# Gated cross attention: batch 0's probability rows turned in two ways, its work reordered, and PSUM banks reassigned

### Which function is being tuned?

```python
memory_proj = jnp.einsum('bme,de->bmd', memory, W_mem)
scores = jnp.einsum('bnd,bmd->bnm', hidden_states, memory_proj) / jnp.sqrt(jnp.float32(D))
attn = jax.nn.softmax(scores, axis=-1)
memory_context = jnp.einsum('bnm,bmd->bnd', attn, memory_proj)
gate_input = jnp.concatenate([hidden_states, memory_context], axis=-1)
gate = jax.nn.sigmoid(jnp.einsum('bnf,df->bnd', gate_input, W_gate) + b_gate)
fused = hidden_states + gate * memory_context
return _rmsnorm(fused, norm_w)
```

### What was edited?

Batch 0's tiles 0 and 1 are turned by VectorE blocks and the DRAM round trip, tiles 2 and 3 still by TensorE. The x gate of tile 3 and x W(1) come ahead of attention(0). The tiles of batches 0 and 1 take the `work` banks in order, and x W loops over k outside and over the halves e inside, for every batch. Sync, ScalarE and VectorE follow in their order of work.

```diff
-        tile_bank = [work[2], work[3], work[0], work[1]]
+        tile_banks = [work, work] + [work[2:4] + work[0:2]] * (B - 2)
...
-        context_bank = [work[2], work[3], work[0], work[1]]
...
             load_ctxt(1)
+            load_ctx(1)
+            store_blocks(0, 0)
+            load_moved(0, 0)
             sp.dma_start(bias[:, :], b_gate.partition_broadcast(P)).then_inc(bias_loaded, 16)
             load_rows(0)
             sp.dma_start(normw[:, :], norm_w.partition_broadcast(P)).then_inc(normw_loaded, 16)
-            load_ctx(1)
...
             xt_first_parts(1, range(KD))
-            for n in range(TN):
-                pt_first_part_from_bank(n)
+            ctxt_first_parts(1)
             act.wait_ge(wmt_loaded, 16)
...
-            ctxt_first_parts(1)
+            for n in range(PAIR, TN):
+                pt_first_part_from_bank(n)
+            for n in range(PAIR):
+                pt_first_part(0, n)
+            for e in range(KE):
+                xw_first_part(1, e)
...
             for b in range(B - 1):
                 c_first_parts(b)
                 ctx_first_parts(b + 1)
-                xw_first_part(b + 1, 0)
+                if b > 0:
+                    xw_first_part(b + 1, 0)
                 if b + 2 < B:
                     xt_first_parts(b + 2, range(3))
-                xw_first_part(b + 1, 1)
+                if b > 0:
+                    xw_first_part(b + 1, 1)
...
             def xw(b):
-                pe.wait_ge(xt_ready, KD * (b + 1))
-                if b > 1:
+                if b == 1:
+                    pe.wait_ge(exp_done, 2)
+                else:
                     pe.wait_ge(v_done, TN * (b - 1))
-                for e in range(KE):
-                    for k in range(KD):
+                for k in range(KD):
+                    pe.wait_ge(xt_ready, KD * b + k + 1)
+                    for e in range(KE):
                         last = xw_part(b, e, k)
-                    last.then_inc(xw_done, 1)
+                        if k == KD - 1:
+                            last.then_inc(xw_done, 1)
...
             def scores(b, n, e):
                 ns = slice(n * P, (n + 1) * P)
+                bank = tile_banks[b][n]
                 if n == 0:
                     pe.wait_ge(xw_ready, KE * b + e + 1)
                     pe.wait_ge(ctxt_ready, KE * b + e + 1)
-                if n < 2 and e == 0 and b > 0:
-                    pe.wait_ge(ct_ready, KE * (b - 1) + n + 1)
-                if n == TN - 1 and e == 0:
+                if bank in ct_bank and e == 0 and b > 0:
+                    pe.wait_ge(ct_ready, KE * (b - 1) + ct_bank.index(bank) + 1)
+                if bank is xw_bank[1] and e == 0:
                     pe.wait_ge(xw_ready, KE * (b + 1))
...
             def attend_ctx(b):
                 if b > 0:
-                    pe.wait_ge(v_done, TN * (b - 1) + 2)
+                    pe.wait_ge(v_done, TN * b)
...
             gate_x(0, 2)
+            gate_x(0, 3)
             pe.wait_ge(ident_done, 1)
-            for n in range(TN):
+            for n in range(PAIR, TN):
                 transposes(0, n)
-            gate_x(0, 3)
+            xw(1)
             attend_ctx(0)

             for b in range(B - 1):
-                xw(b + 1)
+                if b > 0:
+                    xw(b + 1)
                 all_scores(b + 1)
...
             row_max(0, 3)
+            flip(0, 0)
             normalise(0, 1)
+            flip(0, 1)
             normalise(0, 2)
             normalise(0, 3)
             wgm_remainder(1)
-            for n in range(TN):
-                pt_remainder_from_bank(n)
...
+            for n in range(PAIR, TN):
+                pt_remainder_from_bank(n)
+            for n in range(PAIR):
+                pt_remainder(0, n)
+            for e in range(KE):
+                xw_remainder(1, e)
...
             for b in range(B - 1):
                 for e in range(KE):
                     ct_remainder(b, e)
-                for e in range(KE):
-                    xw_remainder(b + 1, e)
+                if b > 0:
+                    for e in range(KE):
+                        xw_remainder(b + 1, e)
```

More of the change, by code:

```diff
@@ L227, in load_rows, with trips @@
                 sp.dma_start(rows[:, :, :], x[b].rearrange("(t p) d -> p t d", p=P)).then_inc(x_loaded, 16)
+            def trips(b, h):
+                return b if h == 0 else b - 1
             def store_blocks(b, h):
-                sp.wait_ge(flip_done, TN * (b - 1) + PAIR * (h + 1))
-                if b > 1:
-                    sp.wait_ge(moved_loaded[h], 16 * (b - 1))
+                sp.wait_ge(flip_done, PAIR if b == 0 else TN * b - PAIR + PAIR * (h + 1))
+                if trips(b, h) > 0:
+                    sp.wait_ge(moved_loaded[h], 16 * trips(b, h))
                 for q in range(QN):
@@ L238, in load_moved @@
             def load_moved(b, h):
-                sp.wait_ge(blocks_stored[h], 16 * QN * b)
-                sp.wait_ge(pt_ready, TN * b)
+                sp.wait_ge(blocks_stored[h], 16 * QN * (trips(b, h) + 1))
+                if b > 0:
+                    sp.wait_ge(pt_ready, TN * b)
                 sp.dma_start(moved[:, h].rearrange("p q t s i -> p (q t s i)"),
@@ L440, in exponentials @@
                 act.wait_ge(max_done, TN * b + n + 1)
-                nc.scalar.activation(prob[:, n, :], tile_bank[n][:, :], ACT.Exp, bias=neg_max[:, n:n + 1],
+                nc.scalar.activation(prob[:, n, :], tile_banks[b][n][:, :], ACT.Exp, bias=neg_max[:, n:n + 1],
                                      accum_out=row_sum[:, n:n + 1]).then_inc(exp_done, 1)
             def pt_first_part_from_bank(n):
-                act.wait_ge(pt_done, n + 1)
+                act.wait_ge(pt_done, n - PAIR + 1)
                 nc.scalar.activation(pt_hi[:, :, n * P:(n + 1) * P],
-                                     tile_bank[n][:, :].rearrange("p (m j) -> p m j", j=P), ACT.Copy)\
+                                     tile_banks[0][n][:, :].rearrange("p (m j) -> p m j", j=P), ACT.Copy)\
                     .then_inc(pt_hi_done, 1)
             def pt_first_part(b, n):
-                act.wait_ge(moved_loaded[n // PAIR], 16 * b)
+                act.wait_ge(moved_loaded[n // PAIR], 16 * (b + 1 if n < PAIR else b))
                 nc.scalar.activation(in_tile_order(pt_hi, n), moved[:, n // PAIR, :, n % PAIR], ACT.Copy)\
@@ L605, in scores @@
                     pe.wait_ge(ctxt_ready, KE * b + e + 1)
-                if n < 2 and e == 0 and b > 0:
-                    pe.wait_ge(ct_ready, KE * (b - 1) + n + 1)
-                if n == TN - 1 and e == 0:
+                if bank in ct_bank and e == 0 and b > 0:
+                    pe.wait_ge(ct_ready, KE * (b - 1) + ct_bank.index(bank) + 1)
+                if bank is xw_bank[1] and e == 0:
                     pe.wait_ge(xw_ready, KE * (b + 1))
-                last = product(tile_bank[n][:, :], xw_hi[:, e, ns], xw_lo[:, e, ns],
+                last = product(bank[:, :], xw_hi[:, e, ns], xw_lo[:, e, ns],
                                ctxt_hi[:, e, :], ctxt_lo[:, e, :], e == 0, e == KE - 1)
@@ L626, in transposes @@
                     ms = slice(m * P, (m + 1) * P)
-                    last = nc.tensor.transpose(tile_bank[n][:, ms], prob[:, n, ms], ident[:, :])
+                    last = nc.tensor.transpose(tile_banks[b][n][:, ms], prob[:, n, ms], ident[:, :])
                 last.then_inc(pt_done, 1)
@@ L667, in context @@
                     pe.wait_ge(exp_done, TN * (b + 1) + n + 1)
-                last = product(context_bank[n][:, :], ct_hi[:, e, ns], ct_lo[:, e, ns],
+                last = product(tile_banks[b + 1][n][:, :], ct_hi[:, e, ns], ct_lo[:, e, ns],
                                wmt_hi[:, e, :], wmt_lo[:, e, :], e == 0, e == KE - 1)
@@ L759, in row_max @@
                 dve.wait_ge(scores_done, TN * b + n + 1)
-                nc.vector.tensor_reduce(neg_max[:, n:n + 1], tile_bank[n][:, :], AX.X, ALU.max, negate=True)\
+                nc.vector.tensor_reduce(neg_max[:, n:n + 1], tile_banks[b][n][:, :], AX.X, ALU.max, negate=True)\
                     .then_inc(max_done, 1)
@@ L783, in gated_context @@
                 nc.vector.scalar_tensor_tensor(out=v[:, n % 2, cols], in0=z[:, n % 2, cols], scalar=1.0,
-                                               in1=(last_context_bank if b == B - 1 else context_bank)[i][:, cols], op0=ALU.add, op1=ALU.mult)\
+                                               in1=(last_context_bank if b == B - 1 else tile_banks[b + 1])[i][:, cols], op0=ALU.add, op1=ALU.mult)\
                     .then_inc(v_done, 1)
@@ L814, in flip @@
                 dve.wait_ge(prob_ready, TN * b + n + 1)
-                if b > 1:
-                    dve.wait_ge(blocks_stored[h], 16 * QN * (b - 1))
+                before = b if h == 0 else b - 1
+                if before > 0:
+                    dve.wait_ge(blocks_stored[h], 16 * QN * before)
```

(6 more changed lines are left out.)

### What did one profiled run look like?

The page is one execution under the profiler, slowest core; times in us unless marked ns, Lnnn a source line. Parts: engine busy times, 40 slices in busy tenths (PEclk is TensorE's granted clock), DMA queues, the critical chain, the costliest instruction groups (busy, mean ns, idle before and its releaser), DMA issues.

```text
span 171.9 us, 2085 instructions
## 1 busy us (share of the span) xinstructions
PE 164.6 (96%) x728; PEld 134.3 (78%) x728; DVE 97.3 (57%) x171; ACT 78.2 (45%) x165; POOL 71.6 (42%) x80
## 2 busy tenths in 40 slices
PE   7999999999999999999999999999999999999950
PEld 2688888888888888888888888888888888888850
DVE  0687475623269969111379969011289878025782
ACT  2577746833742278014741477015160573114542
POOL 1000911972950298703940498505000593003941
PEclk9999999999999999999999999999999999999997
DMA  2999898063316864390302865430004766610033
GB/s 89 327 374 409 293 236 350 0 244 122 121 37 254 217 231 154 103 332 28 122 0 69 214 208 205 161 126 0 0 0 108 180 205 244 180 64 0 6 134 110
DMA packets 12923, 26.88 MB, mean 156 GB/s; under 512 B 1264, under 2 KB 5104, under 8 KB 12528
## 3 DMA queue, kind: packets, MB, share of 16 engines
q1 hardware_dynamic: 12768, 26.61, 46.9%
q10 hardware_dynamic: 144, 0.13, 0.2%
HBM read 19.40 MB, written 7.34 MB: 156 GB/s over the span
## 4 chain that ended last, share of the span: by engine, by line
PE 91%; POOL 3%; DVE 1%; issue 1%; ACT 1%; POOLq 0%; DVEq 0%; ACTq 0%
PE work L534 15%; PE work L532 15%; PE work L533 15%; PE gate L534 12%; PE gate L532 12%; PE gate L533 12%; PE gate L685 3%; POOL rows L321 1%; PE work L551 1%; PE gate L568 1%; PE work L556 1%; PE gate L572 1%; PE gate L577 1%; PE work L561 1%; PE work L627 1%
## 5 line engine op out<-in xcount | busy, mean ns | idle before, releaser
L321 POOL TENSOR_TENSOR rows<-v,rows 128x512 f32<-128x512 f32 x12 | 15.5, 1294 | 47.5 <-DVE v L783 47.4
L733 DVE TENSOR_TENSOR ct_lo<-work,ct_hi 128x512 fp32r<-128x512 f32 x8 | 5.5, 692 | 30.3 <-ACT ct_hi L458 30.3
L532 PE MATMUL gate<-wg_hi,xt_hi 128*128 128x512 f32 x56 | 21.9, 391 | 0.0
L534 PE MATMUL gate<-wg_hi,xt_lo 128*128 128x512 f32 x56 | 21.8, 389 | 0.0
L533 PE MATMUL gate<-wg_lo,xt_hi 128*128 128x512 f32 x56 | 21.8, 389 | 0.0
L303 POOL TENSOR_TENSOR ctxt_lo<-ctxt_raw,ctxt_hi 128x512 fp32r<-128x512 f32 x8 | 13.8, 1750 | 17.1 <-ACT ctxt_hi L395 17.1
L458 ACT ACTIVATE ct_hi<-work 128x512 fp32r<-128x512 f32 x8 | 4.8, 598 | 33.2 <-PE work L534 33.2
L418 ACT ACTIVATE z<-z 128x512 f32<-128x512 f32 (+1 forms) x17 | 10.0, 601 | 19.8 <-DVE z L775 19.8
L303 POOL TENSOR_TENSOR ctx_lo<-ctx_raw,ctx_hi 128x512 fp32r<-128x512 f32 x8 | 10.1, 1289 | 20.5 <-ACT ctx_hi L404 20.5
L303 POOL TENSOR_TENSOR xt_lo<-xt_raw,xt_hi 128x512 fp32r<-128x512 f32 x12 | 15.2, 1298 | 7.2 <-ACT xt_hi L413 7.0
L441 ACT ACTIVATE prob<-work,neg_max 128x512 f32<-128x512 f32 x16 | 11.0, 689 | 12.7 <-DVE neg_max L760 12.7
(11 more groups left out here) (95 smaller groups left out, 391.2 us busy)
## 6 DMA issues: line engine op xcount, KB each, us to landing
rows<-x_dram SPq DMA_DIRECT2D x4, 1024.0 KB, 5.6
out_dram<-rows SPq DMA_DIRECT2D x15, 256.0 KB, 2.1
xt_raw<-x_t_dram SPq DMA_DIRECT2D x3, 1024.0 KB, 4.8
blocks<-raw_then_blocks SPq DMA_DIRECT2D x24, 128.0 KB, 2.3
raw_then_blocks<-blocks SPq DMA_DIRECT2D x6, 512.0 KB, 4.3
ctxt_raw<-ctx_t_dram SPq DMA_DIRECT2D x4, 512.0 KB, 4.1
ctx_raw<-ctx_dram SPq DMA_DIRECT2D x4, 512.0 KB, 5.8
xt_raw<-x_t_dram SPq DMA_DIRECT2D x4, 256.0 KB, 5.3
```

Of the source, the lines that this page charges most:

```text
L321: nc.gpsimd.tensor_tensor(rows[:, n, cols], v[:, n % 2, cols], rows[:, n, cols], ALU.add)\
L532: nc.tensor.matmul(bank, w_hi, m_hi, start=start, stop=False)
L534: return nc.tensor.matmul(bank, w_lo, m_hi, start=False, stop=stop)
L733: nc.vector.tensor_tensor(lo, whole, hi.bitcast(F32), ALU.subtract).then_inc(done, 1)
```

### What were the times without the change?

| what | before |
|---|---|
| time, median of 3 runs | 174.0 us (173.86 to 174.09) |
| profiled execution: its own time | 174.01 us |
| profiled execution: span | 171.9 us |
| TensorE matmul (PE) busy | 164.6 us, 96% |
| VectorE (DVE) busy | 97.3 us, 57% |
| ScalarE (ACT) busy | 78.2 us, 45% |
| GpSimd (POOL) busy | 71.6 us, 42% |
| chain that ended last | PE 91%; POOL 3%; DVE 1%; issue 1%; ACT 1% |
| mean granted TensorE clock | 0.994 |

### What did the forecast say?

The prediction took TensorE to bound the kernel from the warm-up to its last product. Its sum was 174.0 - 0.87 (transposes) + 1.85 (x W) = 175.0 us, between 174.2 and 176.2; slower by over 0.2% had chance 0.80.

### Did it help?

New time over old: 1.0114, so slower.

The changed kernel takes 175.65 us (median of 5 runs, 175.19 to 176.58) against 173.92 us for the kernel before (173.68 to 174.09): a ratio of 1.0114, 95% interval 1.0094 to 1.0134. It is 1.7 us slower; 1.0 us was forecast. The span of the profiled execution grew from 171.9 to 173.4 us.

A forecast was written before the change was run, and what follows sets the result against it.

The forecast's parts named there:

- The transposes removed: Batch 0 on TensorE: eight of sixteen transposes, which took 1.75 us, stay, so 0.87 us leaves the path.
- The waits before the scores: x W of batches 2 and 3: TensorE waits about 0.86 us each time for the remainder of half 0.
- The late second half: Batch 2: ScalarE's three copies of 1.66 us between the halves make the second about 0.1 us too late.
- The round trip fits: Batch 0, tiles 0 and 1: load ends at 36 to 37 us, copies and remainders about 2 us later, attention near 39.6.
- together about 1.85 us are added: Sum for x W of batches 2 and 3: two TensorE waits of about 0.86 us and a second half 0.1 us late.

### Why was the prediction right in direction and too small?

**Main cause.** The kernel became slower because x W of batches 2 and 3 now alternates its two halves. Half 0 is finished only four matmul slots (0.91 us) before the scores that need it, while copying its first part and making its remainder takes until 1.80 us after its last product has begun. TensorE, which has no other idle time there, loses 1.05 and 1.03 us in the two batches. Undoing this alone in the changed kernel gave 173.04 us against 173.85 before, and both stretches from x W to the scores went back to 10.88 us. Doing it alone in the kernel before gave 175.95 us, 2.1 us more. With the distance raised to seven slots the stretches lost 0.37 and 0.36 us: the price follows the distance, and alternating as such showed no price of its own.

**What the trace and the skill say together.** In batch 2 the scores' first matmul started 0.89 us behind its slot; by the profile TensorE was idle for 0.74 us of that. The Trainium skill, page "TensorE: Matmul & The Clock Gate", section "Step-by-step: what each phase is for", says that only weight loads are pulled ahead while matmuls stay in program order. The traces agree: in the wait no later matmul was run. Nor did a weight load go ahead of this wait: the one of the first score started together with its matmul, at 83.97 us, where in the kernel before it started 0.23 us ahead of it.

**The transposes removed: right.** Eight fewer transposes were to give 0.87 us. They took 1.75 us for sixteen and 0.87 us for eight; x W(2) began at 78.56 us before and at 77.64 after, 0.92 us sooner, of which 0.05 us were there already at the scores of batch 0.

**The waits before the scores: the mechanism right, the size a little small.** Forecast were 0.86 us for each of two batches and 0.1 us for the second half, called 1.85 us together though these terms make 1.82; measured were 1.05 + 1.03 = 2.08 us. The wait itself came nearly as worked out (0.89 us). What was left out is the restart: after the wait the first matmul lasted 0.50 us instead of 0.39, the second started 0.34 us after it, not 0.23, and with some slower slots 0.14 to 0.16 us went in each batch. The late second half did not come about: its remainder ended at 85.96 us, and the first score that needs it started at 86.15. Most of these 0.19 us are the restart's, so the forecast was not far off there: the restart covered this wait.

**The round trip fits: right, and in part by luck.** It was forecast that the trip would end at 36 to 37 us, its copies and remainders about 2 us later, and so tiles 0 and 1 would be ready before the attention at 39.6 us. Their load was issued at 31.50 us, ScalarE's copies of them began at 34.91, VectorE's last remainder ended at 38.74, and the attention began at 39.55: 0.8 us to spare, and no wait of TensorE. The trip ended over 1 us sooner than forecast, and the copies and remainders took 3.8 us, not 2; the two errors offset each other. So the extra turns, stores and load cost no time on this path.

**The step that fell short: "together about 1.85 us are added".** It is a sum of what happens on TensorE, and takes the end of the program, where TensorE no longer sets the time, as unchanged. There VectorE began its first product of the last epilogue 0.45 us after the tanh it waited for, before 0.08 us; from TensorE's last context stage to the end it took 173.4 - 165.40 = 8.0 us, before 171.9 - 164.24 = 7.7 us. The delay was in every kernel that holds the change of batch 0 and VectorE's program unpadded, also with the alternation undone, and not with the alternation alone. With sixteen idle instructions put into VectorE's program it fell back to 0.08 us, and the kernel took 175.14 us, 0.89 us over the kernel before measured beside it (174.25 us), where the changed kernel was 1.73 us over. The end of the program accounts for 0.33 us of that; what makes up the rest was not shown. So the delay goes with where the instruction stands in VectorE's program; what happens at that place was not shown.

**The sum, as measured in the spans:** -0.88 + 2.08 + 0.33 = 1.53 us, against 173.4 - 171.9 = 1.5 us. The times differ by 1.7 us: two of the five runs of the changed kernel lay 3.2 us above their spans, the others 2.1 to 2.2 us. What makes up that part stays open. Without the alternation the kernel gained 0.8 us, though 0.88 us of transposes less 0.33 us at the end would be 0.55; in that profiled execution the scores of batch 0 began at 19.24 us, against 19.59 in the changed kernel and 19.64 in the kernel before, in code that is the same, so the first loads, too, move these times by some tenths.

### What carries over to other kernels?

When an engine fills its stretch, an interleaved loop over two accumulators is not neutral: it moves the end of the first one right up to its consumer, so count the slots from the last product of each accumulator to the first use and compare them with the time that copy and remainder take (here 0.91 us against 1.80 us). Where other work lies between, as for batch 1 here, interleaving made no wait; it should then be limited to that place. A change that adds instructions to an engine can also move a delay into the tail of the program: compare the tails of two traces before the whole difference is put down to the change's idea.

### What did the runs show that was not expected?

**A delay tied to a place in an engine's program.** 0.37 us (0.45 against 0.08) on one VectorE instruction, in the same place in three kernels with the same VectorE program, gone with sixteen small instructions ahead of it. Its cause stays open.

**VectorE and GpSimd in each other's way.** The change moved both `wmt_lo` remainders on VectorE under work of GpSimd. Timelines of VectorE and GpSimd in the kernel before:

```profile
34.19 0.68 DVE L877 SCALAR_TENSOR_TENSOR wmt_lo<-wmt_raw,wmt_hi 128x512 fp32r<-128x512 f32 x1
34.79 0.69 DVE L877 SCALAR_TENSOR_TENSOR wmt_lo<-wmt_raw,wmt_hi 128x512 fp32r<-128x512 f32 x1
34.86 1.76 POOL L303 TENSOR_TENSOR ctxt_lo<-ctxt_raw,ctxt_hi 128x512 fp32r<-128x512 f32 x1 [0.58 <-ACT ctxt_hi L395]
```

and of VectorE in the changed kernel:

```profile
32.22 1.33 DVE L895 SCALAR_TENSOR_TENSOR wmt_lo<-wmt_raw,wmt_hi 128x512 fp32r<-128x512 f32 x1 [2.61 <-ACT wmt_hi L500]
33.47 1.77 DVE L895 SCALAR_TENSOR_TENSOR wmt_lo<-wmt_raw,wmt_hi 128x512 fp32r<-128x512 f32 x1
...
35.76 0.67 DVE L750 TENSOR_TENSOR pt_lo<-work,pt_hi 128x512 fp32r<-128x512 f32 x1
36.36 0.68 DVE L750 TENSOR_TENSOR pt_lo<-raw_then_blocks,pt_hi 128x512 fp32r<-128x512 f32 x1
36.96 1.78 DVE L750 TENSOR_TENSOR pt_lo<-raw_then_blocks,pt_hi 128x512 fp32r<-128x512 f32 x1
```

with GpSimd's timeline beside it:

```profile
32.95 1.74 POOL L308 TENSOR_TENSOR xt_lo<-xt_raw,xt_hi 128x512 fp32r<-128x512 f32 x1
34.66 1.74 POOL L308 TENSOR_TENSOR ctxt_lo<-ctxt_raw,ctxt_hi 128x512 fp32r<-128x512 f32 x1
36.36 1.83 POOL L308 TENSOR_TENSOR ctxt_lo<-ctxt_raw,ctxt_hi 128x512 fp32r<-128x512 f32 x1
```

The two `wmt_lo` remainders took 0.68 and 0.69 us before, where the second ran beside a GpSimd instruction that took 1.76 us, and 1.33 and 1.77 us now. Of the remainders of turned rows, which are read from SBUF, tile 1's took 1.78 us, but tile 0's kept its 0.68 us, and the GpSimd instruction that started with it took 1.83 us; its remainders of `ctx`, of the same size, take 1.29 us on average in that kernel. One read from a PSUM bank under GpSimd work took 0.67 us. The Trainium skill, page "SBUF — State Buffer", section "Who interferes with whom", says that a VectorE instruction with two SBUF inputs contends with a GpSimd instruction that reads SBUF, and one with at most one SBUF input, outside the two-port modes, does not. These rows agree: where both read SBUF, the one or the other took longer. It cost no time here, since 0.8 us was left before the attention; remainders of turned rows can pay this, and none read from a PSUM bank did in these rows.
